# Unit order in a conditioned transformer sequence: lone maxima, the last tree, and where Pool makes the third bf16 parts

## The chip, the cores and the metric

One NeuronCore of a Trainium2 chip runs the whole program. The metric is the device time of one execution in microseconds (us); the median of the runs is compared. TensorE does the matmuls, VectorE (DVE in the rows) and ScalarE (ACT) the element work, Pool (GpSimd) small and side work, and SP issues the DMAs.

## The reference, cut to what matters

The input is x of shape (4, 256, 144) and a conditioning vector per batch element. Three transformer layers follow one another, and then a rotation:

```python
# layer 0, 1, 2:  h = modulate(layernorm(x)); q, k, v = h @ W_qkv + b   (16 heads of 9)
#                 (layer 2 also normalises q and k per head)
#                 x = x + gate * (softmax(q k^T / 3) v) @ W_proj
#                 h = modulate(layernorm(x))
#                 x = x + gate * mlp(h)        (layer 1: 4 experts, the best 2 mixed)
# layer 3:        U = qr(P);  R = expm(skew(silu(c) @ W.T + b))
#                 x = x + ((x U) R - x U) U^T
```

## The kernel before, in words

The work is cut into 12 units: unit u is layer u // 4 for batch element u % 4 with its 256 rows. A unit's main loop has 8 groups, 0 to 7, of two heads each. The program of every engine is written out by hand; engines meet only in semaphores, and each engine runs its own program in order. Three PSUM buffers D and two buffers A are handed round in a fixed order.

While unit u weighs its heads (weights, L1872: scores again, transposed, with the negated row maxima as one more row; ScalarE's exp at L1096; values, L1886), the same loop works for its neighbours: the first scores and row maxima of unit u + 1, the MLP of unit u - 1, the bf16 parts of q and k of unit u + 2, and the first normalisation of unit u + 3. Units 5 to 8 carry the MLP of layer 1 with its four experts in their groups 1 to 5; the program calls this `several(u)`.

*Scores in three bf16 parts.* q and k are cut into three bf16 parts so that bf16 matmuls give nearly f32 scores. The first part is ScalarE's (L951 or L991), the second too (second_casts, L1009), the third is Pool's (third_parts, L820, two instructions in a unit). SP stores each part to DRAM (store_part, L624) and loads it again in the stacked layout that the matmuls want (stack, L555: 24 loads a unit). Unit u + 2's third parts are made in unit u, in group 0 where u + 2 is below 8, in group 4 (`SPREAD_AT + 1`) for units 8 to 11.

*SP's program.* For each unit u, in this order:

```python
for r in range(9 * u - 9, min(9 * u, DR - 1)): skew_row(r)   # L708, units 1 to 7
load_maxima(u + 1)                                           # L713, waits for the copy of nm
store_parts(u + 3); stack_parts(u + 3)                       # L721; each store waits for its part
```

store_parts(u + 3) waits for the parts of unit u + 3, which are made while the other engines are in unit u + 1. weights(u, 0) at the head of a unit waits on TensorE for load_maxima(u).

*Maxima.* The row maxima of unit u + 1 are negated and kept in nm. VectorE reduces every second head from PSUM (maxima, L1315); the others are cast to bf16 by ScalarE (L999), and VectorE reduces them four at a time in a tree (odd_maxima, L1325 and L1327, in groups 4 and 7). A pair of heads which stands alone in its group is a lone one; `scores_at` says at which of three places in a group the pairs go. At the end of group 7 TensorE transposes nm, after some idle matmuls on the identity matrix (keep_clock, L1717), ScalarE copies it (L1016), and SP loads it as one more row of QS (L655).

*Splitting the next input.* cut_input(u + 3) (L1199 to L1202) cuts the remainder columns of the normalised input of unit u + 3 into bf16 parts hS, in group 7; q and k of unit u + 3 wait for it at the end of the unit.

*The QR on the side.* In groups 1 to 7 of units 1 to 8 one Householder step each runs between VectorE (update of Pt at L1364, shuffle, two sums) and Pool (L857 to L866): Pool's last step, L866, releases VectorE's next update. Pool also multiplies weights and gates (L831, L843).

Of the kernel before, what the change touches and what calls it, by code (L numbers as in the profile page):

```python
# [5 lines left out]
def cond_sequence_kernel(nc, t, out):  # L6
# [25 lines left out]
    B, T, C = 4, 256, 144  # L32
# [3 lines left out]
    H, HD = 16, 9  # L36
# [3 lines left out]
    NL, NU = 3, 12  # L40
    NE = 4
    EXPERTS = [1, NE, 1]
# [34 lines left out]
    def scores_at(u, g, i):  # L77


        counts = (0, 2, 1, 2, 1, 1, 1, 0) if mlp_end(u) > 3 else (0, 1, 2, 2, 1, 1, 1, 0)  # L80
        n, first = counts[g], sum(counts[:g])
        done = ((0, 0, 0, 0), (0, 0, 0, 1), (0, 1, 1, 2))[n]
        return range(2 * (first + done[i]), 2 * (first + done[i + 1]))

    ODD_AT = {4: (0, 4), 7: (4, 8)}
    GATED_AT = 2, 6
# [3 lines left out]
    SPREAD_AT = 3  # L90
# [19 lines left out]
    def mlp_end(u):  # L110

        return 1 + EXPERTS[(u - 1) // B] if u >= 1 else 0
# [5 lines left out]
    def norm_at(u):  # L118


        return (5, 6, 6) if several(u) else (3, 4, 5)

    def several(u):
        return mlp_end(u) > 3

# [3 lines left out]
    def idle_at(u):  # L129

        if u <= B:
            return {"s": {(2, 0): 2, (5, 2): 8, (6, 2): 6} if u >= 1 else {}, "t3": 8, "nm": 8, "proj": 0}
        if u <= 2 * B:
            return {"s": {}, "t3": 6 if u == B + 1 else 2, "nm": 6, "proj": 2}
        return {"s": {(1, 2): 4} if u == NU - 2 else {}, "t3": 6, "nm": 4, "proj": 4}


# [108 lines left out]
    with ctx:  # L246
        def sb(name, shape, dt=F32):
            return ctx.enter_context(nc.sbuf_tensor(name, shape, dt))
# [40 lines left out]
        nm = [sb(f"nm{i}", [P, NT, H], BF16) for i in range(2)]  # L289
# [440 lines left out]
        def _(pool):  # L730
# [73 lines left out]
            def deviation(n):  # L804

                pool.wait_ge(var_done, n + 1)
                if n >= 1:
                    pool.wait_ge(xh_ready, NT * n)
                nc.gpsimd.tensor_tensor(rstd[:, :], ve[:, :], mhalf[:, :].to_broadcast([P, NT]),  # L809
                                        ALU.pow).then_inc(rstd_done, 1)  # L810
# [88 lines left out]
            for u in range(NU + 1):  # L899
                if u >= 1:  # L900
                    deviation(LN_ORDER.index((2, u - 1)))
                for g in range(H // 2):
                    if u < NU:
                        for name in rotation_jobs(u, g)[0]:
                            rotation(name)
                    if g == 0 and u + 2 < 2 * B or g == SPREAD_AT + 1 and 2 * B <= u + 2 < NU:
                        if g == 0 and u >= 1:
                            pool.wait_ge(xh_copied, LN_ORDER.index((2, u - 1)) + 1)
                        third_parts(u + 2)
                    if u < NU and g == (GATED_AT[0] if u else GATED_FIRST):  # L910
                        gated_projection(u)
                    if u < NU and g == GATED_AT[1] and EXPERTS[u // B] == 1:
                        gated_mlp(u)
                    if u < NU:
                        for name in rotation_jobs(u, g)[1]:
                            rotation(name)
                    if u + 3 < NU and g == norm_at(u)[0]:
                        deviation(LN_ORDER.index((1, u + 3)))
# [219 lines left out]
        def _(dve):  # L1138
# [78 lines left out]
            def cut_input(u):  # L1217
                used(dve, ("t1", u))
                if u >= 1:
                    written(dve, ("v", u - 1))  # L1220
                cut(hS[0:SR, :], hF[:, :], level[0:SR, 2:3], level[0:SR, 3:4]).then_inc(hs_done, 1)
                dve.wait_ge(hs_done, u + 1)
# [95 lines left out]
            def odd_maxima(u, lo, hi):  # L1318

                for pair in range(lo, hi):  # L1320
                    used(dve, ("s", u, 2 * pair + 1))
                n = T
                while n > T // 4:
                    n //= 2
                    link(nc.vector.tensor_tensor(sc[:, lo:hi, :, 0:n], sc[:, lo:hi, :, 0:n], sc[:, lo:hi, :, n:2 * n],  # L1325
                                                 ALU.max))
                nc.vector.tensor_reduce(nm[u % 2][:, :, HP + lo:HP + hi].rearrange("p n h -> p h n"),  # L1327
                                        sc[:, lo:hi, :, 0:n], AX.X, ALU.max, negate=True).then_inc(nm_done, 1)
# [276 lines left out]
            for u in range(NU + 1):  # L1605
                if u == 1:
                    dve.wait_ge(consts, CONSTS)
                if u >= 1:
                    used(dve, ("proj", u - 1))
                    moments((u - 1) % B)  # L1610
                    if u == NU:
                        rotate_input(1)
                    normalise(ln_no(2, u - 1), (u - 1) % B)
                if u > B and mlp_input_at(u) == (0, 0):
                    cut_mlp_input(u - 1)
                if 2 * B <= u + 2 < NU:
                    variances(u + 2)
                if u > B and mlp_input_at(u) == (0, 1):
                    cut_mlp_input(u - 1)
                for g in range(H // 2):  # L1620
                    if u == g == 0:
                        gate_rows()
                    if u == 0 and g - 1 in ADA_AT:
                        modulation_rows(ADA_AT[g - 1])
                    if g == 2 and u >= 1 and (u - 1) // B != 1:
                        if u == NU:
                            rotate(1)
                        cut_mlp_input(u - 1)
                        if u == NU:
                            rotate_input(2)  # L1630
                            rotate(2)
                    if g == H // 2 - 1 and u + 3 < NU:
                        cut_input(u + 3)
                    for i in range(3):
                        if u + 1 < NU:
                            for h in scores_at(u, g, i)[::2]:
                                maxima(u + 1, h)
                            if i == 0 and g in ODD_AT:
                                odd_maxima(u + 1, *ODD_AT[g])
                        if g == 1 and i == 0 and u >= 1 and (u - 1) // B == 1:  # L1640
                            mlp_gates(u - 1)
                        if g == 2 and i == 1 and 2 * B <= u + 2 < NU:
                            inverse_deviations(u + 2)
                        if i == 0 and u + 3 < NU and g == norm_at(u)[1]:
                            normalise(ln_no(1, u + 3), (u + 3) % B)
                        if i == 0 and u < NU:
                            for name in rotation_jobs(u, g)[0]:
                                if name not in V_JOBS:
                                    rotation(name)
                        if i == 1 and u >= 1:  # L1650
                            for e in mlp_at(u - 1, g)[1]:
                                mixture(u - 1, e)
                    if g == SPREAD_AT and 2 * B <= u + 2 < NU:
                        second_parts(u + 2)
                    if u == 0 and g in REP_AT:
                        modulation(REP_AT[g])
                    if (u, g) in CUT_AT:
                        cut_weights(CUT_AT[u, g])
                    if g == 2 and u == B:
                        dve.wait_ge(qkv_in[2], 16)  # L1660
                        centre(Wqkv[:, 2, 0:2 * C], gm)
                    if g in DIVIDE_AT and u < NU:
                        divide(u, DIVIDE_AT[g])
                    if u < NU:
                        for name in rotation_jobs(u, g)[1]:
                            if name not in V_JOBS:
                                rotation(name)
                    if u + 3 < NU and g == norm_at(u)[0]:
                        norm_1(u + 3)
                if u == NU - 1:  # L1670
                    rotate_input(0)
                if u < NU:
                    divide(u, OG - 1)
                if u == NU - 1:
                    rotate(0)
                if u < NU and several(u):
                    residual(u)
                if u + 3 < 2 * B:
                    second_parts(u + 3)
                if u < NU and not several(u):  # L1680
                    residual(u)
# [551 lines left out]
```

## Time and profile before

| | |
|---|---|
| median of 3 runs | 628.94 us (628.24 to 630.02) |
| profiled execution | 626.47 us, span 623.6 us, mean granted TensorE clock 0.889 |
| busy | PE 498.8 us (80%), DVE 436.0 (70%), ACT 321.3 (52%), POOL 279.9 (45%) |
| units 5, 6, 7, 8, by VectorE's residual | 264.61 to 317.29 to 374.84 to 430.86 to 493.59 us |

Busy shares are means over stages with different limits. The chain of waits follows the work that ended last back through its releasers. In a timeline the bracket at the end of a row is the idle time of that engine before the row, and what ended it.

### The profile page before, as it was taken

What the parts mean: (1) busy time and instruction counts of PE and PEld (TensorE: products, weight loads), DVE (VectorE), ACT (ScalarE), POOL (GpSimd) and SP (SyncE); (2) the same over time, 40 slices, a digit from 0 to 9 for tenths busy, and PEclk for the clock granted to TensorE, in tenths of its full rate; (3) what the DMA queues carried; (4) which work ended last, traced back from release to release, by engine and by line L of the source; (5) the groups of instructions that cost most, each with busy time, mean ns of one, the idle gap of its engine ahead of it and who ended that gap; (6) DMA issues with size and microseconds to landing.
All of it is one profiled execution on the core that took longest, in us unless ns stands there. A gap on an engine that the chain in (4) does not pass through costs nothing.

```text
span 623.6 us, 12203 instructions
## 1 busy us (share of the span) xinstructions
PE 498.8 (80%) x4052; PEld 335.5 (54%) x4052; DVE 436.0 (70%) x1397; ACT 321.3 (52%) x461; POOL 279.9 (45%) x662
## 2 busy tenths in 40 slices
PE   7687777776887688799688878968996887798886
PEld 5453254454564455567456545645674554555554
DVE  7756788788788787864765875686867577655452
ACT  2445536336246355278458727764874284363521
POOL 4540667667467666635425452454436253110100
PEclk9875689789688988789799959988998799998999
DMA  6637337112002011020000110020002002000000
GB/s 175 171 88 220 83 86 209 43 31 67 16 22 68 1 45 44 8 70 12 1 2 2 38 49 2 2 68 21 1 9 78 2 2 73 15 2 2 1 11 28
DMA packets 47519, 29.11 MB, mean 47 GB/s; under 512 B 6036, under 2 KB 45534, under 8 KB 47332
## 3 DMA queue, kind: packets, MB, share of 16 engines
q1 hardware_dynamic: 46486, 27.90, 16.0%
q8 instruction: 32, 0.52, 0.4%
q10 hardware_dynamic: 972, 0.44, 0.3%
q14 instruction: 29, 0.24, 0.1%
HBM read 22.28 MB, written 5.94 MB: 45 GB/s over the span
## 4 chain that ended last, share of the span: by engine, by line
DVE 32%; PE 30%; POOL 18%; issue 14%; ACT 3%; DMA 1%; SPq 1%; POOLq 0%; DVEq 0%; ACTq 0%
PE D L2093 4%; PE A L2070 4%; PE O L1896 3%; DVE Pt L1364 3%; POOL qsc L859 3%; DVE vb L1501 3%; DVE sc L1325 3%; POOL qsc L864 2%; DVE nm L1315 2%; POOL rstd L809 2%; PE D L1793 2%; POOL qsc L863 2%; DVE xh L1249 2%; PE D L2106 2%; POOL qsc L865 2%
## 5 line engine op out<-in xcount | busy, mean ns | idle before, releaser
L1096 ACT ACTIVATE PT<-A 128x1024 f32<-128x1024 f32 x96 | 98.2, 1023 | 55.5 <-PE A L1882 54.9
L1717 PE MATMUL D<-ident 128*128 128x128 f32 x512 | 84.9, 325 | 20.7 <-DVE nm L1315 20.3
L999 ACT CAST sc<-D 128x512 bf16<-128x512 f32 x96 | 56.1, 585 | 75.9 <-PE D L1844 71.4
L1717 PEld LDWEIGHTS D<-ident 128*128 128x128 f32 x512 | 75.6, 231 | 33.3 <-DVE nm L1315 24.2
L857 POOL TENSOR_SCALAR qsc<-vb 64x1 f32<-64x1 f32 x64 | 19.2, 300 | 149.3 <-DVE vb L1501 149.3
L1315 DVE TENSOR_REDUCE nm<-D 128x2 bf16<-128x512 f32 x96 | 66.0, 692 | 15.7 <-PE D L1844 12.2
L2070 PE MATMUL A<-h2T,W 128*128 128x256 f32 (+1 forms) x240 | 73.8, 399 | 1.5 <-ACT G L1031 1.4
L1844 PE MATMUL D<-KS,QS 54*128 54x256 bf16 x352 | 37.2, 290 | 36.5 <-DVE nm L1315 28.4
L1896 PE MATMUL O<-PT,V 128*32 128x256 f32 x768 | 64.4, 458 | 1.0 <-ACT PT L1096 0.5
L1364 DVE SCALAR_TENSOR_TENSOR Pt<-vb,qsc,Pt 64x143 f32<-64x143 f32 (+31 forms) x64 | 34.5, 538 | 32.2 <-POOL qsc L866 32.0
L809 POOL TENSOR_TENSOR rstd<-ve,mhalf 128x2 f32<-128x2 f32 x24 | 16.8, 699 | 77.8 <-DVE ve L1241 77.8
L2070 PEld LDWEIGHTS A<-h2T,W 128*128 128x128 f32 (+1 forms) x240 | 34.4, 182 | 18.4 <-issue 9.5
L2093 PE MATMUL D<-W,G 128*128 128x144 f32 (+1 forms) x320 | 44.3, 287 | 0.0
L2093 PEld LDWEIGHTS D<-W,G 128*128 128x128 f32 (+1 forms) x320 | 40.9, 190 | 3.7 <-issue 0.8
L1882 PE MATMUL A<-QS,KS 55*128 55x256 bf16 x384 | 40.5, 291 | 2.4 <-DMA QS<-nmT 1.2
L859 POOL TENSOR_TENSOR qsc<-qsc,phalf 64x1 f32<-64x1 f32 x64 | 39.0, 609 | 5.3
L1844 PEld LDWEIGHTS D<-KS,QS 54*128 54x128 bf16 x352 | 12.2, 96 | 52.9 <-issue 20.1
L1031 ACT ACTIVATE G<-A 128x1024 f32<-128x1024 f32 (+1 forms) x48 | 33.5, 702 | 12.6 <-PE A L2075 11.6
L864 POOL TENSOR_TENSOR qsc<-qsc,mone 64x1 f32<-64x1 f32 x64 | 36.8, 575 | 5.3
L1896 PEld LDWEIGHTS O<-PT,V 128*32 128x32 f32 x768 | 25.4, 123 | 22.2 <-issue 15.0
L2075 PE MATMUL A<-h2S,W1S 99*128 99x256 bf16 (+1 forms) x120 | 33.1, 276 | 3.4 <-DVE h2S L1202 3.4
L820 POOL TENSOR_TENSOR parts<-r,parts 96x512 bf16<-96x512 f32 (+2 forms) x24 | 23.7, 1007 | 22.4 <-ACT parts L1009 18.3
(284 smaller groups left out, 1034.0 us busy)
## 6 DMA issues: line engine op xcount, KB each, us to landing
parts_scratch<-parts SPq DMA_DIRECT2D x36, 144.0 KB
QS<-parts_scratch SPq DMA_DIRECT2D x144, 36.0 KB
KS<-parts_scratch SPq DMA_DIRECT2D x132, 36.0 KB
W<-in_L_cond_w_dram SPq DMA_DIRECT2D x10, 288.0 KB
gates<-gates_scratch SPq DMA_DIRECT2D x3, 576.0 KB, 6.4
W<-in_L_cond_W_dram SPq DMA_DIRECT2D x1, 1134.0 KB
WF<-in_L_cond_w_dram SPq DMA_DIRECT2D x5, 216.0 KB
x<-in_x_dram SPq DMA_DIRECT2D x4, 144.0 KB, 3.7
```

What stands on the lines that cost most here:

```text
L859: link(nc.gpsimd.tensor_tensor(norm, qsc[:, 0:1], phalf[0:DR, :], ALU.pow))
L864: link(nc.gpsimd.tensor_tensor(g, g, mone[:, :], ALU.pow))
L999: release(nc.scalar.copy(sc[:, h // 2, :, :], D(name)[:, :].rearrange("p (n k) -> p n k", n=NT)), name)
L1096: release(nc.scalar.activation(PT[:, n % NPT, :, :], A(name)[:, :, :], ACT.Exp, scale=SCALE), name)
L1315: release(nc.vector.tensor_reduce(nm[u % 2][:, :, h // 2], D(name)[:, :].rearrange("p (n k) -> p n k", n=NT), AX.X, ALU.max, negate=True), ...
L1364: nc.vector.scalar_tensor_tensor(Pt[:, j + 1:C], vb[:, j + 1:C], w, Pt[:, j + 1:C], ALU.mult, ALU.add).then_inc(qr_done, 1)
L1717: mm(into, ident[:, :], ident[:, :], start=True, stop=True)
L1844: last = mm(d[e][:, k * T:(k + 1) * T], QS[i][rows, h // 2, k * P:(k + 1) * P], KS[i][rows, h // 2, :], start=True, stop=True)
L1882: last = mm(a[:, 2 * e + k, :], KS[i][rows, g, k * P:(k + 1) * P], QS[i][rows, g, :], start=True, stop=True)
L1896: last = mm(O[32 * j:32 * j + 32, :], V[u % 3][:, k, 4 * q + j, :], PT[:, (2 * n + j // 2) % NPT, 2 * (j % 2) + k, :], start=e == 0 and k ...
L2070: mm(o, W1[L][:, e, c * P:c * P + rows], h2T[:, :], start=True, stop=False)
L2093: last = mm(o, G[0:rows, at % 2, c, k * P:(k + 1) * P], w2[0:rows, c, :], start=c == 0, stop=c == FC)
```

## The change

Five edits, all of them for units 5 to 8 (`several(u)`), and the third one for units 6 to 8 alone:

- In group 6 the pair of heads goes to the first of three places (`alone`). On VectorE the lone maximum then stands ahead of the normalisation and the row steps of that group.
- In group 7 cut_input comes after the tree (odd_maxima) and not before it.
- Pool makes the third parts of units 8, 9 and 10 in group 6 of units 6, 7 and 8, after that group's QR step, and not in group 4. Unit 9 still makes those of unit 11 in group 4.
- In unit 8 Pool's gated_mlp goes from group 6 to group 7.
- Ahead of the transposes of the maxima stand 4 idle matmuls and not 6.

```diff
@@ def scores_at(u, g, i)
-        done = ((0, 0, 0, 0), (0, 0, 0, 1), (0, 1, 1, 2))[n]
+        alone = mlp_end(u) > 3 and g > NE + 1
+        done = ((0, 0, 0, 0), (0, 1, 1, 1) if alone else (0, 0, 0, 1), (0, 1, 1, 2))[n]
...
+    def third_at(u):
+        return H // 2 - 2 if several(u) else SPREAD_AT + 1
...
-            return {"s": {}, "t3": 6 if u == B + 1 else 2, "nm": 6, "proj": 2}
+            return {"s": {}, "t3": 6 if u == B + 1 else 2, "nm": 4, "proj": 2}
@@ Pool
-                    if g == 0 and u + 2 < 2 * B or g == SPREAD_AT + 1 and 2 * B <= u + 2 < NU:
+                    if g == 0 and u + 2 < 2 * B or g == third_at(u) and 2 * B <= u + 2 < NU:
...
-                    if u < NU and g == GATED_AT[1] and EXPERTS[u // B] == 1:
+                    if u < NU and g == GATED_AT[1] + several(u) and EXPERTS[u // B] == 1:
@@ VectorE
-                    if g == H // 2 - 1 and u + 3 < NU:
+                    if g == H // 2 - 1 and u + 3 < NU and not several(u):
                         cut_input(u + 3)
                     for i in range(3):
...
                                 odd_maxima(u + 1, *ODD_AT[g])
+                        if i == 0 and g == H // 2 - 1 and u + 3 < NU and several(u):
+                            cut_input(u + 3)
```

## Rows read from the trace of the kernel before

**Rows 1.** The page: the chain that ended last, share of the span by engine

```profile
DVE 32%; PE 30%; POOL 18%; issue 14%; ACT 3%; DMA 1%; SPq 1%; POOLq 0%; DVEq 0%; ACTq 0%
```

**Rows 2.** Waits of SP's queue: engine, line, releaser, us in total, times, longest

```profile
SPq L624 <- POOL parts L820: 16.7, 9, 2.4
```

**Rows 3.** Timeline of SP, unit 6: start us, us, queue, line, operation, output and input, count

```profile
356.22 2.20 SPq L555 DMA_DIRECT2D QS<-parts_scratch  x6
...
365.10 5.40 SPq L700 DMA_DIRECT2D Up<-skew_scratch  x9
370.60 1.33 SPq L655 DMA_DIRECT2D QS<-nmT  x2
```

**Rows 4.** Timeline, end of unit 6: ScalarE's copy of the maxima

```profile
369.47 0.36 ACT L1016 COPY nmT<-D 16x256 bf16<-16x256 bf16 x1 [3.29 <-PE D L1869]
```

**Rows 5.** Timeline, groups 6 and 7 of unit 5: VectorE, and Pool's last step

```profile
306.24 0.62 DVE L1249 TENSOR_SCALAR xh<-x,mv,rstd 128x144 f32<-128x144 f32 x2 [0.82 <-POOL rstd L809]
...
308.16 0.68 DVE L1315 TENSOR_REDUCE nm<-D 128x2 bf16<-128x512 f32 x1
...
309.23 0.29 DVE L1199 CAST cut<-hF 96x256 bf16<-96x256 f32 x1 [0.38 <-ACT hF L938]
...
311.18 0.65 POOL L866 TENSOR_SCALAR qsc<-qsc,below 64x1 f32<-64x1 f32 x1
...
312.75 0.31 DVE L1364 SCALAR_TENSOR_TENSOR Pt<-vb,qsc,Pt 64x105 f32<-64x105 f32 x1
...
314.20 0.45 DVE L1346 STREAM_TRANSPOSE ob<-O 128x256 f32<-128x256 f32 x1 [0.28 <-PE O L1896]
```

**Rows 6.** Timeline, groups 4 and 5 of unit 6: third parts, update, fc2, mixture

```profile
353.06 2.73 PE L2093 MATMUL D<-W,G 128*128 128x144 f32 x20
...
353.53 2.27 POOL L820 TENSOR_TENSOR parts<-r,parts 72x512 bf16<-72x512 f32 x2
353.60 2.32 DVE L1364 SCALAR_TENSOR_TENSOR Pt<-vb,qsc,Pt 64x100 f32<-64x100 f32 x1 [1.39 <-POOL qsc L866]
...
356.70 0.63 DVE L1562 SCALAR_TENSOR_TENSOR acc<-D,cw,acc 128x144 f32<-128x144 f32 x2
```

**Rows 7.** Timeline: Pool's last step of group 6 in units 6, 7 and 8

```profile
367.26 0.65 POOL L866 TENSOR_SCALAR qsc<-qsc,below 64x1 f32<-64x1 f32 x1
...
424.75 0.65 POOL L866 TENSOR_SCALAR qsc<-qsc,below 64x1 f32<-64x1 f32 x1
...
481.45 0.33 POOL L866 TENSOR_SCALAR qsc<-qsc,below 64x1 f32<-64x1 f32 x1
```

**Rows 8.** Timeline, group 7 of unit 8: the split beside Pool's product of weights and gates

```profile
481.67 2.08 DVE L1199 CAST cut<-hF 96x256 bf16<-96x256 f32 x1 [2.06 <-ACT hF L938]
```

**Rows 9.** Timeline, unit 7: the third parts, and the loads of the maxima

```profile
411.03 2.27 POOL L820 TENSOR_TENSOR parts<-r,parts 72x512 bf16<-72x512 f32 x2
...
428.60 1.33 SPq L655 DMA_DIRECT2D QS<-nmT  x2
```

**Rows 10.** Timeline, unit 0: loads of the maxima, and TensorE's first matmul on them

```profile
39.10 1.38 SPq L655 DMA_DIRECT2D QS<-nmT  x2
...
41.65 0.39 PE L1882 MATMUL A<-QS,KS 55*128 55x256 bf16 x4 [1.17 <-DMA QS<-nmT]
```

**Rows 11.** Timeline: TensorE's first matmuls of units 7, 8 and 9, transposes of unit 7

```profile
375.75 0.39 PE L1882 MATMUL A<-QS,KS 55*128 55x256 bf16 x4
...
377.83 0.44 PE L1766 MATMUL D<-ident,xh 128*128 128x128 f32 x2 [1.05 <-DVE xh L1249]
...
431.77 0.39 PE L1882 MATMUL A<-QS,KS 55*128 55x256 bf16 x4
...
494.51 0.39 PE L1882 MATMUL A<-QS,KS 55*128 55x256 bf16 x4
```

**Rows 12.** Busy time by stretch, end of unit 6: us, PE, PEld, DVE, ACT, POOL, PEclk, DMA

```profile
369.00:373.10 4.10, 4.04 (x24) 2.25 (x25) 2.46 (x11) 0.36 (x1) 2.85 (x8) 0.51 0.01 2
373.10:376.00 2.90, 2.90 (x24) 2.21 (x22) 1.09 (x5) 1.31 (x3) 0.00 (x0) 1.00 0.03 6
```

## The prediction, made before the change was run

> **What bounds the kernel now.** The page comes first: its chain of work that ended last is shared out among VectorE, TensorE and Pool, with no engine above a third of the span [rows 1]. So a stage is bound by whoever ends last there, and the stages the change touches have to be read one at a time. For a change that moves a step, the view to read next is that of the waits, and there the waits of the DMA queue's own engine, SP. It shows that SP waits for Pool's third parts in the store at L624, nine times, the longest 2.4 us [rows 2]. So the third view is the timeline of SP alone, over one unit [rows 3]. The reader is to see there that SP works back to back and in the order of its program. The stacking loads start at 356.22 and are followed at 365.10 by nine row loads for the skew matrix, which end at 370.50; at 370.60 the two loads of the maxima go out. Their data had been ready since 369.83 [rows 4]. What released them was therefore the place in the queue and not the data. The program of SP says why: store_parts(8), stack_parts(8), the skew rows, load_maxima(7). And weights(7, 0), the first thing TensorE does in unit 7, waits for load_maxima(7). So already now the third parts of unit 8, made in unit 6, stand ahead of the start of unit 7 in one queue.
>
> **The edits on VectorE.** In units 5 to 8 the lone maximum of group 6 goes ahead of the normalisation, whose wait for Pool is 0.82 us, while a maximum takes 0.68 [rows 5]: it fits in the wait and costs nothing; if its scores were late it would cost its 0.68. In unit 5, VectorE then comes to the end of the row steps at 308.16 instead of spending 0.68 on the maximum there and waiting for hF until 309.23. From 309.23 to 312.75 it does the split and the tree, 3.52 us. Tree first, from 308.16, both end at 311.68. Next is the update of Pt, which needs Pool's last step (L866), and that ends at 311.83. So the update moves from 312.75 to 311.83, and the division behind it, which also lost 0.28 to TensorE's values [rows 5], by 0.92 + 0.28 = 1.2 us, since the values, behind earlier maxima, come earlier too. Unit 5 has no moved third parts: **-1.2 us**. Zero is the other end, if TensorE's projection is then held by its q and k products. The two fewer idle matmuls ahead of the maxima stand beside this tree: nothing either way, unless the clock falls over it.
>
> **The third parts leave group 4.** In unit 6 Pool works on them from 353.53 to 355.80, and VectorE's update of Pt, begun at 353.60, takes 2.32 us [rows 6] where the same line takes 0.31 in unit 5 [rows 5]. So 2.0 us go. But next on VectorE is the mixture, which started at 356.70 and needs fc2 of TensorE, which ends at 353.06 + 2.73 = 355.79; with 0.04 for the handover the mixture can start at 355.83 [rows 6]. The gain up to group 6 is 0.87 us in unit 6; I take the same for unit 7 and none for unit 8.
>
> **What the moved step takes with it.** In group 6 the third parts follow Pool's last step of that group. That ends at 367.91 in unit 6, 425.40 in unit 7 and 481.78 in unit 8 [rows 7]. Less the 0.87 in units 6 and 7, and with 2.27 for the third parts, they end at 369.31, 426.80 and 484.05.
>
> Pool and VectorE get in each other's way. Beside the split and the tree, L866 took 0.65 in units 6 and 7, against 0.33 in unit 8 [rows 7], where VectorE had stood idle until 481.67 [rows 8]. In group 5 it was VectorE that had to wait, until both of Pool's instructions were over [rows 6]. The Trainium skill has the rule in its page "SBUF — State Buffer" (section "Who interferes with whom"): whichever of VectorE and Pool takes the ports they share first keeps them for its whole instruction, and the other is blocked. By that rule VectorE's split, now behind the tree, could hold up each third-part instruction (rival 1), and the update could slip in between Pool's two, after some 1.15 us; the row shows 2.32, so I go by the row: once started, the third parts take their 2.27.
>
> Now the queue: before, from their end at 355.80 to the loads of the maxima at 370.60 were 14.80 us in unit 6 [rows 3, 6], and from 413.30 to 428.60 15.30 us in unit 7 [rows 9]; all of it is the last store, the stacking loads and the skew rows. These still have to be issued between the two. Unit 8 has no skew rows: 365.10 - 355.80 = 9.30 us. So the loads of the maxima go out at 384.11, 442.10 and 493.35. From the issue to TensorE's first matmul on the data is 41.65 - 39.10 = 2.55 us, the one place where TensorE waits for them now [rows 10]. TensorE could start unit 7, 8 and 9 at 386.66, 444.65 and 495.90, where it started at 375.75, 431.77 and 494.51 [rows 11]: 10.91, 12.88 and 1.39 us later. All gains in units 6 to 8 beyond the 0.87 lie behind this wait and are worth nothing.
>
> Part of it is taken in by a wait that TensorE had anyway. Before, it ended the first pair of transposes at 378.27, 2.52 us after the unit's first matmul, 1.05 of which it waited for the normalised rows [rows 11]; after the long wait these are ready, and 1.47 us of work are left. That is at full clock. After an idle of some 10 us I expect the lower level: in the end of unit 6, behind a far shorter one, the granted clock was 0.51 for 4.1 us and then 1.00 [rows 12], the 1.2 and the 2.4 GHz level. At the lower level the 1.47 are 2.94. So the start of unit 7 is late by 10.91 - 2.52 + 2.94 = **11.3** (9.9 at full clock), that of unit 8 by 12.88 + 0.42 = **13.3** (11.8), and unit 9, which had no such wait there, by 1.39, and with 4.1 us at half rate by 2.05 more: **3.4** (1.4).
>
> The other readers of the moved step are not late. ScalarE's q and k work at the unit's end comes after 369.31, and the scores of unit 8 in group 1 of unit 7 need stacking loads that are issued 5.4 us ahead of the maxima. The other move in unit 8, Pool's product of weights and gates in group 7, falls in the same shadow; it is nothing, or its 1.79 us of the split (2.08 against 0.29) [rows 5, 8] go, hidden.
>
> Sum: -1.2 + 11.3 + 13.3 + 3.4 = **+26.8 us** (at full clock -1.2 + 9.9 + 11.8 + 1.4 = +21.9). Against the profiled execution's 626.47 that is 653.3; the median of the runs is 628.94, 2.47 above it, and I put the sum on the median: **655.7 us**.
>
> **Rivals.**
> 1. The third parts are held up by VectorE's split: two instructions that lose 0.32 us each in three units, +1.9, 657.6 us. For it the 0.65 of L866 [rows 7]; against it, the split ends about when the third parts start, and the update of Pt did not get past them in unit 6 [rows 6]. Chance 0.08.
> 2. The clock stays low for the unit's first groups: 5 us more at half rate after each of the three waits, 2.5 each, +7.5: 663 us. For it, 0.51 over 4.1 us though TensorE was busy in it [rows 12]; against it, it did rise at 373.1. Chance 0.07.
> 3. The queue drains faster: if half of the 14.80, 15.30 and 9.30 was waiting for transfers and not issuing, 19.7 us less (the unit 9 term then below zero is hidden): about 638 us. Against it, 14.80 and 15.30 are nearly the same in two units, which looks like issuing. Chance 0.05.
> 4. The other side: faster. The one mechanism would be that SP's loads of the maxima are not held. It decides at the third parts' end: unit 7's loads must land by 375.75, so the third parts would have to end by 375.75 - 2.55 - 14.80 = 358.4; on Pool they come 10.9 us later. Were it so, the tree ahead of the split brings 1.2 us in each of four units, the emptied group 4 0.87 twice, unit 8's split 1.8, together 8.3, of which the third parts, now on the update of group 7, take up to 2.0 back in three units: about 5 net, 624 us. Chance 0.04.
> 5. The moved step is not the one SP waits for, and only unit 5's order counts: 627.7 us. The diff moves this very call: chance 0.02.
>
> **How the numbers follow.** The forecast, 655.7 us, has 0.74, with a range of its own from 649 (full clock, 650.8, and some error of the queue) to 660. The range 646 to 663 holds it and rivals 1 and most of 2; outside stay 3 to 5, some 0.11, and a part of 2. A measurement of this kernel tells 0.3%, 1.9 us, from no change. Slower by more than that are the forecast and rivals 1 to 3, 0.94; within it rival 5, 0.02; faster rival 4, 0.04.
>
> **What would show it.** Right: in units 6 and 7 SP's last store, stacking loads and skew rows stand behind the third parts of group 6, the loads of the maxima follow some 15 us after those, and TensorE's largest wait in the trace is new: its first scores of units 7 and 8 for the maxima's DMA, some 10 to 12 us each, with a clock of 0.5 behind it. The update of Pt in group 5 of units 6 and 7 takes 0.3 and the mixture starts with the end of fc2; the tree of unit 5 ends some 2.5 us sooner. Wrong: loads of the maxima that go out next to their copy in units 6 and 7, or a unit 7 that starts on time.

## The result, and the profile after the change

The changed kernel takes **665.39 us** (median of 4 runs, 664.64 to 666.81) against 629.48 (628.24 to 630.50) for the kernel before on the same chip: a ratio of **1.0574 (95% interval 1.0547 to 1.0602)**, 35.9 us slower. The forecast was 655.7 us with a range of 646 to 663. The direction and the place were right; the size was not, and the time lies above the range.

The profiled execution of the changed kernel took 664.64 us, 38.2 us more than that of before. In what follows line numbers are those of the changed kernel, which stand 4 to 6 higher than before: L820 is now L824, L624 is L628, L655 is L659, L1364 is L1368, L1882 is L1888; in the rows of the experiments they stand a few lines off again.

The page first: its span and busy times, and its chain of waits by engine.

```profile
span 662.2 us, 12175 instructions
...
PE 513.0 (77%) x4036; PEld 344.4 (52%) x4036; DVE 434.7 (66%) x1397; ACT 322.2 (49%) x461; POOL 281.1 (42%) x662
...
PE 37%; DVE 26%; POOL 14%; issue 12%; SPq 7%; DMA 2%; ACT 2%; POOLq 0%; DVEq 0%; ACTq 0%
```

Two things are new against [rows 1]. SP's queue (SPq), 1% of the chain before, has 7%, some 46 us of 662.2. And TensorE is busy for 513.0 us where it was 498.8, though it has 16 instructions fewer: the same matmuls ran longer. The mean granted clock is 0.847, before 0.889.

The next view is the waits, as in [rows 2]: engine, line, releaser, us in total, times, longest.

```profile
SPq L628 <- POOL parts L824: 59.0, 9, 16.9
...
PE A L1888 <- DMA QS<-nmT: 30.2, 4, 11.4
```

SP's wait for the third parts was 16.7 us with a longest of 2.4; now it is 59.0 with a longest of 16.9. And TensorE waits for the maxima's DMA in four places, 30.2 us in all. Where the first of the new waits, ahead of unit 7, comes from is seen in SP's timeline of unit 6, to be laid beside [rows 3] (start us, us, queue, line, operation, output and input, count). Its first row holds three stores, the last of which waits for Pool:

```profile
345.84 22.95 SPq L628 DMA_DIRECT2D parts_scratch<-parts  x3
368.88 2.20 SPq L559 DMA_DIRECT2D QS<-parts_scratch  x6
...
377.76 5.40 SPq L704 DMA_DIRECT2D Up<-skew_scratch  x9
383.26 1.33 SPq L659 DMA_DIRECT2D QS<-nmT  x2
```

and in the timeline of the same unit on the other engines, beside [rows 4, 6, 11]:

```profile
365.02 0.36 ACT L1020 COPY nmT<-D 16x256 bf16<-16x256 bf16 x1 [0.93 <-PE D L1875]
...
366.20 2.26 POOL L824 TENSOR_TENSOR parts<-r,parts 72x512 bf16<-72x512 f32 x2
366.34 2.24 DVE L1368 SCALAR_TENSOR_TENSOR Pt<-vb,qsc,Pt 64x98 f32<-64x98 f32 x1 [0.75 <-POOL qsc L870]
...
385.77 0.61 PE L1888 MATMUL A<-QS,KS 55*128 55x256 bf16 x4 [10.76 <-DMA QS<-nmT]
...
457.87 0.61 PE L1888 MATMUL A<-QS,KS 55*128 55x256 bf16 x4 [11.38 <-DMA QS<-nmT]
...
527.92 0.61 PE L1888 MATMUL A<-QS,KS 55*128 55x256 bf16 x4 [7.45 <-DMA QS<-nmT]
```

The maxima were copied at 365.38, 4.5 us sooner than before. But the third parts end at 368.46, SP's last store, its stacking loads and its skew rows follow on that, and the loads of the maxima go out at 383.26, 14.80 us behind the third parts, just as before. TensorE starts units 7, 8 and 9 after waits of 10.76, 11.38 and 7.45 us.

What the forecast did not foresee stands behind these waits, in the busy time by stretch (columns as in [rows 12]: us, PE, PEld, DVE, ACT, POOL, PEclk, DMA). Unit 7:

```profile
377.77:385.77 8.00, 0.00 (x0) 0.00 (x1) 0.00 (x0) 0.00 (x0) 0.00 (x0) 0.50 0.05 13
385.77:389.77 4.00, 4.00 (x22) 3.14 (x26) 0.29 (x1) 2.09 (x4) 0.00 (x0) 0.50 0.01 4
389.77:393.77 4.00, 4.00 (x23) 2.73 (x20) 1.68 (x4) 1.44 (x3) 0.00 (x0) 0.50 0.00 0
393.77:397.77 4.00, 4.00 (x15) 2.47 (x16) 2.59 (x17) 2.08 (x3) 0.00 (x0) 0.50 0.00 0
397.77:401.77 4.00, 3.54 (x21) 1.97 (x20) 1.74 (x8) 2.88 (x4) 2.63 (x8) 0.94 0.01 2
```

TensorE is busy without a gap from 385.77, and yet the granted clock is 0.50, the 1.2 GHz level, for 12 us, and only then goes up to the 2.4 GHz level. In unit 8 it stays there for about 15 us, in unit 9 for about 7:

```profile
457.80:461.80 4.00, 3.93 (x22) 3.07 (x26) 0.23 (x1) 2.04 (x3) 0.00 (x0) 0.50 0.00 0
...
465.80:469.80 4.00, 4.00 (x16) 2.91 (x16) 1.70 (x11) 1.25 (x3) 0.00 (x0) 0.50 0.00 0
470.00:474.00 4.00, 4.00 (x19) 2.02 (x17) 2.44 (x13) 2.13 (x4) 1.94 (x6) 0.58 0.00 0
```

### The profile page after: what moved, and what is told of

The parts are those of the page before. It is cut to its first block, busy times and chain, and to the rows that moved or that the text cites. A ratio compares the mean times of both kernels' runs of the same rounds, so it can differ in the third digit from the quotient of the medians.

```text
span 662.2 us, 12175 instructions
## 1 busy us (share of the span) xinstructions
PE 513.0 (77%) x4036; PEld 344.4 (52%) x4036; DVE 434.7 (66%) x1397; ACT 322.2 (49%) x461; POOL 281.1 (42%) x662
## 4 chain that ended last, share of the span: by engine, by line
PE 37%; DVE 26%; POOL 14%; issue 12%; SPq 7%; DMA 2%; ACT 2%; POOLq 0%; DVEq 0%; ACTq 0%
PE A L2076 8%; PE D L2099 7%; SPq L559 4%; PE O L1902 3%; DVE nm L1319 3%; DVE vb L1505 2%; POOL qsc L863 2%; PE D L1723 2%; PE A L2081 2%; POOL rstd L813 2%; POOL qsc L868 2%; PE D L1850 2%; DVE Pt L1368 2%; DVE xh L1253 2%; DVE sc L1329 2%
## 5 line engine op out<-in xcount | busy, mean ns | idle before, releaser
L1723 PEld LDWEIGHTS D<-ident 128*128 128x128 f32 x496 | 73.5, 231 | 33.7 <-DVE nm L1319 21.5
L2076 PE MATMUL A<-h2T,W 128*128 128x256 f32 (+1 forms) x240 | 83.8, 441 | 1.0 <-ACT G L1035 0.7
L1888 PE MATMUL A<-QS,KS 55*128 55x256 bf16 x384 | 41.4, 297 | 30.7 <-DMA QS<-nmT 30.2
L1368 DVE SCALAR_TENSOR_TENSOR Pt<-vb,qsc,Pt 64x143 f32<-64x143 f32 (+31 forms) x64 | 33.9, 530 | 32.1 <-POOL qsc L870 31.9
L2076 PEld LDWEIGHTS A<-h2T,W 128*128 128x128 f32 (+1 forms) x240 | 38.8, 204 | 20.9 <-issue 14.2
L868 POOL TENSOR_TENSOR qsc<-qsc,mone 64x1 f32<-64x1 f32 x64 | 38.7, 604 | 5.3
L1888 PEld LDWEIGHTS A<-QS,KS 55*128 55x128 bf16 x384 | 12.0, 97 | 55.0 <-DMA QS<-nmT 31.7
L2081 PE MATMUL A<-h2S,W1S 99*128 99x256 bf16 (+1 forms) x120 | 36.1, 301 | 4.0 <-DVE h2S L1206 4.0
```

Of the source, the lines that this page charges most:

```text
L868: link(nc.gpsimd.tensor_tensor(g, g, mone[:, :], ALU.pow))
L1723: mm(into, ident[:, :], ident[:, :], start=True, stop=True)
L1888: last = mm(a[:, 2 * e + k, :], KS[i][rows, g, k * P:(k + 1) * P], QS[i][rows, g, :], start=True, stop=True)
L2076: mm(o, W1[L][:, e, c * P:c * P + rows], h2T[:, :], start=True, stop=False)
L2081: last = mm(o, W1S[L][:, e, c * P:c * P + rows], h2S[:, :], start=False, stop=True)
```

## Where the 37.9 us lie

The start of each group of weights on TensorE (L1888 here, L1882 before) is a mark that both traces have. Its time after less its time before, in the two profiled executions, gives the loss up to that point, and the steps between the marks can be set beside the forecast's own terms:

| stretch | mark at its end, after - before | step | forecast |
|---|---|---|---|
| up to the start of unit 6 | -1.27 | -1.27 | -1.2 |
| unit 6, and the wait ahead of unit 7 | +10.02 | +11.29 | +10.91 |
| unit 7, groups 0 and 1 | +13.88 | +3.86 | +0.42 |
| unit 7, groups 2 to 7, and the wait ahead of unit 8 | +26.10 | +12.22 | +12.88 |
| unit 8, groups 0 and 1 | +31.40 | +5.30 | +0.42 |
| unit 8, groups 2 to 7, and the wait ahead of unit 9 | +33.41 | +2.01 | +1.39 |
| unit 9, groups 0 to 2 | +38.15 | +4.74 | +2.05 |
| the rest | +37.92 | -0.23 | 0 |

The three waits come to 25.5 us where 25.2 were forecast. The groups behind them lose 13.9 us where 2.9 were forecast. These 11.0 us are the miss in the profiled executions (37.9 less 26.8 is 11.1; by the medians it is 35.9 less 26.8, 9.1). Of the 4.74 in unit 9, 1.6 come in group 2 and do not belong to the wait: the kernel with the reordered queue below, which does not wait there, loses 1.57 us at the same mark. The experiments had to show two things: that the queue really is the whole cause, and that the clock really is what the groups behind the waits lose.

## The experiments

The kernel before ran on the same chip beside each: 628.32 us beside the third parts back, the third parts alone, the skew rows and the shorter rows of idle matmuls, 629.18 beside the other four. "After" in a diff is the changed kernel.

### The third parts back in group 4, all other edits kept

```diff
 def third_at(u):
-    return H // 2 - 2 if several(u) else SPREAD_AT + 1
+    return SPREAD_AT + 1
```

> The changed kernel with the third parts back in group 4; its other edits stay. Theory (the moved step holds SP's queue): TensorE's waits for the loads of the maxima (10.8, 11.4 and 7.5 us) and the low clock behind them are gone, and only what the other edits bring is left, 0.8 us in unit 5 and as much in the next three: 623 to 630 us. Rival (the order of tree and split, or the lone maximum, costs the time at the ends of the units): most of the 36 us stay, above 640 us.

Measured: **618.3 us** (616.51 to 620.59, 6 runs), ratio 0.9842 (0.9815 to 0.9870). The loss is gone, so it hangs on the third parts' place; and there is a gain, larger than expected: the edits that are left bring 10 us. This is the fastest version of the study, ahead of both kernels. Why its gain is larger is taken up by the last two runs.

### The third parts moved, all else as before

```diff
+def third_at(u):
+    return H // 2 - 2 if several(u) else SPREAD_AT + 1
...
-    ... g == SPREAD_AT + 1 and 2 * B <= u + 2 < NU:
+    ... g == third_at(u) and 2 * B <= u + 2 < NU:
```

> The kernel before with one edit, the third parts in group 6 of units 6, 7 and 8. Theory (queue): nearly the whole loss, 662 to 670 us; a little more than the full change, as the third parts end later behind the old order. Rival (order of VectorE's work): under 645 us.

Measured: 658.72 us (656.93 to 660.83), ratio 1.0476 (1.0437 to 1.0516), a little below what was expected. The edit alone makes 30 of the 36 us. TensorE waits 9.86 and 9.07 us for the maxima's loads ahead of units 7 and 8 and not ahead of unit 9. There, in the old order, the split (L1202) takes 4.30 us beside Pool's third parts and its product, TensorE stands for 4.78 us at the transposes of the maxima, and the loads have landed when it comes to unit 9. Its windows behind the first two waits:

```profile
389.97:393.97 4.00, 4.00 (x22) 3.13 (x26) 0.29 (x1) 2.10 (x4) 0.00 (x0) 0.51 0.02 4
393.97:397.97 4.00, 4.00 (x35) 2.81 (x28) 2.75 (x8) 2.03 (x4) 0.00 (x0) 1.00 0.00 0
459.33:463.33 4.00, 4.00 (x22) 3.14 (x26) 0.29 (x1) 2.10 (x4) 0.00 (x0) 0.50 0.01 4
463.33:467.33 4.00, 4.00 (x35) 2.64 (x31) 2.54 (x7) 1.44 (x3) 0.00 (x0) 0.50 0.00 0
467.33:471.33 4.00, 4.00 (x15) 2.84 (x16) 1.73 (x12) 1.32 (x3) 0.00 (x0) 0.50 0.00 0
```

After 9.86 us of waiting the clock is low for 4 us, as the forecast had it from [rows 12]; after 9.07 us it is low for 12. Groups 0 and 1 lose 0.33 us in the first case and 4.19 in the second, against the kernel before. So the 4 us of the forecast do occur, but they are not the rule, and the length of the wait does not tell which comes. From the start of unit 6 on the marks lose 30.2 us here and 39.2 in the changed kernel. Of the 9.0 between them 3.5 are groups 0 and 1 of unit 7, with their shorter stretch of low clock, and 6.8 lie between group 7 of unit 8 and group 3 of unit 9.

### SP's queue put in another order, the third parts left in group 6

SP stores and stacks the first two parts of units 8 to 10, then issues the skew rows and the loads of the maxima, and only then stores and stacks the third part.

```diff
+            def parts_around_maxima(u):
...
+                for p in range(2):
+                    store_part(u, p)
+                for p in range(2):
+                    stack_part(u, p)
+                skew_rows(u - 2)
+                load_maxima(u - 1)
+                store_part(u, 2)
+                stack_part(u, 2)
```

> The changed kernel with its third parts in group 6, but in SP's program for units 8, 9 and 10 the order is: stores and stacking loads of the first two parts, skew rows, loads of the next unit's maxima, and only then the store and the stacking loads of the third parts. Theory (only the place in SP's queue costs the time, not that the third parts are late for anyone): all of the 36 us come back and the gains of the other edits show, 616 to 626 us. Rival (the third parts themselves are late for the scores of the next unit or for ScalarE): above 635 us.

Measured: 624.69 us (620.60 to 626.40, 9 runs), ratio 0.9931 (0.9896 to 0.9966). SP's timeline of unit 6 in this kernel:

```profile
363.02 5.41 SPq L704 DMA_DIRECT2D Up<-skew_scratch  x9
368.53 1.33 SPq L659 DMA_DIRECT2D QS<-nmT  x2
371.46 0.30 SPq L628 DMA_DIRECT2D parts_scratch<-parts  x1
```

The loads go out at 368.53 and not at 383.26, TensorE's wait for the maxima's DMA is down to one of 1.0 us in unit 0, where it stood before too [rows 10], and all that the change had lost against the kernel before comes back, with the third parts still made in group 6. This shows the mechanism: what delayed TensorE was the place of the maxima behind the third parts in one queue, not that the third parts were late for their own readers. It stays some 6 us behind the first experiment, where the third parts are in group 4. The marks place that at the ends of units 6, 7 and 8: from group 7 to the next unit's start this kernel loses 3.6, 3.1 and 1.9 us on the first experiment, 8.6 in all. VectorE's update of Pt in group 7 stands there beside the third parts, in unit 6 for 2.24 us against 0.31. As SP's order differs too, this is read from the traces and not shown by a run.

### The skew rows issued earlier

The skew rows are 5.4 us of the queue between the third parts and the maxima. Here 13 a unit go out from unit 1 on, so that units 6 and 7 have none.

```diff
-                    for r in range(9 * u - 9, min(9 * u, DR - 1)):
+                    for r in range(min(13 * u - 13, DR - 1), min(13 * u, DR - 1)):
```

> The changed kernel with SP's skew rows all loaded in units 1 to 5 (13 in a unit), so that the nine of unit 6 and the nine of unit 7 (5.4 us each) no longer stand between the third parts and the loads of the maxima. Theory (queue): the waits at the head of units 7 and 8 shrink by 5.4 us each, that of unit 9 stays: 654.6 us, 652 to 656. Rival (the maxima's loads are late for another reason than what stands ahead of them in the queue): 664 to 667 us.

Measured: 650.73 us (648.66 to 652.33), ratio 1.035 (1.0317 to 1.0383), 14.7 us less than the changed kernel and below the range that was expected. Against the same marks as above, from group 7 to the next unit's start 6.67 us are lost ahead of unit 7 instead of 12.1, and 8.85 ahead of unit 8 instead of 14.2: 5.4 less each, what the rows take in the queue. TensorE's first scores of unit 7:

```profile
377.53 1.33 SPq L659 DMA_DIRECT2D QS<-nmT  x2
...
380.03 0.61 PE L1888 MATMUL A<-QS,KS 55*128 55x256 bf16 x4 [5.65 <-DMA QS<-nmT]
```

So what the skew rows take in the queue passes one to one into TensorE's wait. Of the 3.9 us beyond these 10.8, 2.9 are at the lower clock of unit 7, whose groups 0 and 1 lost 0.97 us here and 3.86 in the changed kernel; the last 1.0 stays open.

### TensorE kept at work through the wait

Idle matmuls on the identity stand ahead of the wait for the maxima in units 7, 8 and 9, 38, 38 and 26 of them, and in a second kernel 52, 50 and 29. They do nothing for the result; they leave SP and the third parts as they are.

```diff
-                if g == 0:
-                    pe.wait_ge(nm_in[i], 2 * 16 * (u // NQ + 1))
                 name = ("e", u, g)
                 a = a_take(name)
+                if g == 0:
+                    keep_clock(a[:, 0, 0:P], {7: 38, 8: 38, 9: 26}.get(u, 0))
+                    pe.wait_ge(nm_in[i], 2 * 16 * (u // NQ + 1))
```

> The changed kernel with idle matmuls ahead of the wait at the head of units 7 and 8 (38) and 9 (26), which fill the wait and do not lengthen it. Theory that the low clock behind the waits costs some 14 us of the 36 (3.9, 5.3 and 4.7 us in the first groups of units 7, 8 and 9): 651 to 657 us, granted clock near 1.0 in the first 5 us of unit 7. Rival (those first groups are slow because ScalarE and VectorE start cold, in work order and not in clock): 664 to 667 us though the clock is up.

> As the run with idle matmuls ahead of the waits, with 52, 50 and 29 of them, so that less than 1 us of idle is left in each wait. There the idle left (3.9, 3.3 and 1.0 us) still let the clock fall in units 7 and 8 and not in unit 9. Theory (clock): units 7 and 8 keep it now too, some 5 us less than that run, 651 to 654 us, granted clock 1.00 in the first 4 us of units 7, 8 and 9. Rival: no less than 657 us.

Measured: 657.80 us (652.58 to 658.97) for the shorter rows of matmuls, ratio 1.0448 (1.0407 to 1.0489); 653.67 us (652.95 to 658.51) for the longer ones, ratio 1.0413 (1.0361 to 1.0466). Two views, the timeline of TensorE at the start of unit 7 and the busy time in the stretch behind it, with 38 idle matmuls:

```profile
375.81 7.64 PE L1723 MATMUL A<-ident 128*128 128x128 f32 x67
387.34 0.61 PE L1889 MATMUL A<-QS,KS 55*128 55x256 bf16 x4 [3.88 <-DMA QS<-nmT]
```

```profile
387.34:391.34 4.00, 4.00 (x22) 3.14 (x26) 0.29 (x1) 2.10 (x4) 0.00 (x0) 0.50 0.00 0
```

and the same two with 52:

```profile
375.81 9.54 PE L1723 MATMUL A<-ident 128*128 128x128 f32 x84
386.99 0.39 PE L1889 MATMUL A<-QS,KS 55*128 55x256 bf16 x4 [1.64 <-DMA QS<-nmT]
```

```profile
386.99:390.99 4.00, 4.00 (x38) 2.95 (x38) 1.34 (x4) 3.31 (x6) 0.00 (x0) 1.00 0.00 0
```

With 38, 3.88 us of idle time were left and the clock was low behind them all the same, against the expectation; with 52, 1.64 were left, more than the expected 1, and it was not. In unit 8 the two kernels left 3.26 and 1.77 us, and the clock was 0.50 for 12 us and more behind the first and 1.00 behind the second. That fits a time of the shorter rows above the expected 651 to 657. In the second kernel groups 0 and 1 of units 7 and 8 each win 1.3 us on the kernel before (the mark goes from +11.24 to +9.94 and from +23.29 to +21.98), where the changed kernel lost 3.86 and 5.30: at full clock the late start is partly taken in, as the forecast's full-clock sum had it (by 1.05). The start of unit 7 is no earlier for it (+11.24, against +10.02). So the low clock is worth 665.39 - 653.67 = **11.7 us** of the change's loss, by two kernels that differ in the idle matmuls alone. It may be 1.3 us more, as these matmuls also held the start of unit 9 (below).

### Pool's product of weights and gates back in group 6 of unit 8

Edited from the first experiment, the fastest version:

```diff
-                    if u < NU and g == GATED_AT[1] + several(u) and EXPERTS[u // B] == 1:
+                    if u < NU and g == GATED_AT[1] and EXPERTS[u // B] == 1:
```

> The changed kernel with the third parts back in group 4 and Pool's product of weights and gates of unit 8 back in group 6. Theory (in group 6 that product blocks VectorE's next operation on two SBUF inputs, which was 1.8 us of the split before): 1 to 2 us above the run with only the third parts back, 619 to 621 us. Rival (the tree now stands there and hides it): the same time within 0.5 us.

Measured: 620.76 us (617.92 to 622.84), ratio 0.9864 (0.9830 to 0.9898), an interval that overlaps that of the first experiment; the spans of the profiled executions are 616.2 and 616.3 us. By the times this is inconclusive: the median lies 2.5 us above that of the first experiment, within the spread. The traces do show an effect at the place of the edit. In group 7 of unit 8 VectorE's update of Pt takes 1.80 us with the product beside it and 0.30 without, and from there to the start of unit 9 this kernel is 1.5 us behind; in the units after that the first experiment loses as much again. This edit is not where the 10 us come from.

### The split ahead of the tree again

Also from the first experiment:

```diff
-                    if g == H // 2 - 1 and u + 3 < NU and not several(u):
+                    if g == H // 2 - 1 and u + 3 < NU:
                         cut_input(u + 3)
...
-                        if i == 0 and g == H // 2 - 1 and u + 3 < NU and several(u):
-                            cut_input(u + 3)
```

> The changed kernel with the third parts back in group 4 and the split ahead of the last tree, as before the change. Theory (the tree first fills VectorE's wait for hF and lets the maxima go out earlier, 0.8 us in each of units 5 to 7 and more in unit 8): 620 to 625 us. Rival (the gain of the run with the third parts back comes from the lone maxima and the product alone): the same time within 0.5 us.

Measured: 628.12 us (626.58 to 631.43, 12 runs), ratio 0.9985 (0.9959 to 1.0012). The whole gain is gone: with the split first, the other edits together are worth nothing that can be told. The tree ahead of the split is worth 9 to 10 us, more than expected. VectorE's timeline at the end of unit 5 in this kernel, and TensorE's:

```profile
311.75 0.29 DVE L1203 CAST cut<-hF 96x256 bf16<-96x256 f32 x1 [0.99 <-ACT hF L942]
...
313.43 1.21 DVE L1329 TENSOR_TENSOR sc<-sc 128x1024 bf16<-128x1024 bf16 x2
314.67 0.69 DVE L1331 TENSOR_REDUCE nm<-sc 128x8 bf16<-128x512 bf16 x1
...
315.50 0.27 PE L1873 MATMUL D<-identb,nm 128*16 128x128 bf16 x1 [2.35 <-DVE nm L1331]
```

The same place with the tree first (the first experiment, 2.1 us ahead at the start of this group):

```profile
308.58 1.14 DVE L1329 TENSOR_TENSOR sc<-sc 128x1024 bf16<-128x1024 bf16 x2
309.75 0.69 DVE L1331 TENSOR_REDUCE nm<-sc 128x8 bf16<-128x512 bf16 x1
310.36 0.28 DVE L1203 CAST cut<-hF 96x256 bf16<-96x256 f32 x1
...
310.99 0.28 PE L1875 MATMUL D<-identb,nm 128*16 128x128 bf16 x1
```

With the split first, VectorE stands idle for 0.99 us until hF comes, the tree stands behind the split, and TensorE stands for 2.35 us at the transposes of the maxima, with the values and the q and k products queued behind. With the tree first that wait is gone. Over the whole program the two kernels' waits there are (TensorE's line, releaser, us in total, times, longest), with the split first:

```profile
PE D L1873 <- DVE nm L1331: 19.2, 9, 3.6
```

and with the tree first:

```profile
PE D L1875 <- DVE nm L1331: 10.0, 5, 2.8
```

Between the marks of group 7 and of the next unit's start the two kernels differ by 2.27, 2.00, 2.48 and 2.00 us in units 5 to 8: 8.75 in all, and at no other mark of these units by more than 0.8.

## Why the prediction was wrong, by its own steps

**What it had right.** The third parts end where the sum put them, behind the last step of group 6 (368.46 in unit 6; forecast 369.31). The queue between them and the loads of the maxima kept its length: 14.80, 15.46 and 10.03 us against 14.80, 15.30 and 9.30, and with the loads out at 383.26 TensorE starts at 385.77, 2.51 us later, where the forecast had 2.55 from [rows 10]. The three waits cost 25.5 us against 25.2. Group 5's update of Pt in unit 6 takes 0.32 us [rows 6 has 2.32] and the mixture starts 0.03 us after the end of fc2; from the start of unit 6 to its group 7 the marks win 0.82 us, forecast 0.87.

**The step that failed: the low clock.** The forecast took one stretch, 4.1 us at 0.51 [rows 12], as the length of the low clock after each wait, and got 4.9 us out of it (26.8 less the 21.9 at full clock). Measured are 11.7. In units 7 and 8 the forecast even charged the low clock with no more than one pair of transposes, 1.47 us. The clock stayed at 0.50 for about 12, 15 and 7 us, with TensorE busy throughout. Rival 2, the clock low through the first groups, named this and came nearest, at 663 us; it had a chance of 0.07, on the argument that the clock did rise at 373.1. But that stretch followed an idle time far shorter than 10 us, as the forecast itself says (1.13 us), and it is only the end of a longer one. In the trace of before, in the columns of [rows 12], the clock is low from 359.4 on:

```profile
359.40:363.40 4.00, 2.22 (x20) 0.94 (x19) 2.97 (x12) 0.58 (x1) 1.61 (x4) 0.50 0.35 99
363.40:367.40 4.00, 3.75 (x19) 2.91 (x18) 3.42 (x13) 1.92 (x3) 2.81 (x8) 0.50 0.23 67
367.40:369.00 1.60, 0.54 (x3) 0.24 (x2) 1.53 (x4) 0.00 (x0) 0.51 (x1) 0.50 0.02 0
```

So it stayed at 0.50 for some 13.7 us in all, idle times among them, and did not rise over 4.00 us in which TensorE was busy for 3.75. The forecast read the last 4.1 us as the whole, and made them the measure for three stretches behind long waits. With both durations open, 4 us and the whole of the first groups, the rival should have had a chance near the forecast's own, and the range should have reached past it.

**What else is missing from the sum.** At full clock the forecast had +21.9 us; the kernel with the longer idle matmuls stands at 653.67 - 629.18 = 24.5. With the 6.8 us of the clock (11.7 less 4.9) that makes 9.4, against a miss of 9.1 by the medians. The largest part of these 2.6 us is in the start of unit 9, 3.7 us after that of before from group 2 of unit 8 on, against 1.4; two causes are seen in its trace. The loads of the maxima went out at 516.32, so that with 2.55 us TensorE could have started unit 9 at 518.87; it did at 520.15, when the last idle matmul was done, which is 1.3 us. And the third parts, counted from the mark of group 6, ended 1.15 us later than forecast: beside the tree and the split in their new order, two of Pool's steps of that group took 1.22 and 0.76 us where they had taken 0.55 each before. That holds in the changed kernel too, where the third parts of unit 8 are late by 1.17 us.

**The tree, mis-sized, but hidden.** The forecast followed the end of VectorE's own work in unit 5 (the update of Pt and the division) and priced the tree's new place at 1.2 us a unit, 4.8 in four. What it left out was TensorE's wait at the transposes of the maxima, with the values behind it: some 2.2 us a unit. In the changed kernel little of this is seen, as forecast: in units 6 to 8 an earlier end only makes the wait for the loads longer (the maxima were copied at 365.38 and lay there until 383.26). In unit 5, which has no moved third parts, group 7 brought 0.77. There the transposes came 2.4 us sooner than before, counted from the group's first weights, but the values behind them took 1.91 us instead of 1.02, as the granted clock was 0.50 over them (310 to 312 us) and 1.00 before (312 to 314 us). The timeline of before:

```profile
312.98 0.22 PE L1869 MATMUL D<-identb,nm 128*16 128x128 bf16 x1 [1.23 <-DVE nm L1327]
...
313.09 1.02 PE L1896 MATMUL O<-PT,V 128*32 128x256 f32 x13
```

and of after:

```profile
310.07 0.28 PE L1875 MATMUL D<-identb,nm 128*16 128x128 bf16 x1
...
310.25 1.91 PE L1902 MATMUL O<-PT,V 128*32 128x256 f32 x13
```

The -1.27 at the start of unit 6 is not all gain: the mark stood at -0.86 at the start of unit 5 already, ahead of any edit, which is drift between two executions. Unit 5 itself brought 0.4 us where 1.2 were forecast, so that the agreement at this mark is luck.

**The other rivals.** The split did not hold up the third parts (2.26 us for the two instructions, before 2.27): rival 1 is out. It was VectorE's update of group 7 that took 2.24 us beside them and ended only after Pool's second instruction, as in [rows 6]. The Trainium skill, "SBUF — State Buffer", section "Who interferes with whom", has whoever takes the shared ports first keep them for its whole instruction, with the other blocked. With the first of Pool's two instructions (1.15 us) the row agrees; the update stood for the second as well. Rival 3 falls with the measured queue, 14.80, 15.46 and 10.03 us, and rival 5 with the first experiment. Rival 4, the gain when the loads of the maxima are not held, is what happened once the queue was reordered: 624.69 us. That this is near its 624 is in part luck: the tree was worth 8.75 us and not 4.8, and at the ends of units 6 to 8 the kernel with the third parts in group 6 lost 8.6 us on the one with them in group 4, where the rival had up to 6.0.

## What to carry to other kernels

A step that moves later takes with it all that stands behind its wait in an in-order queue, so count that queue from its new end: 14.8 us of stores, stacking loads and skew rows went from hidden to the path, and reordering the queue alone gave back the whole loss against the kernel before. Price a long new wait of TensorE with what follows it: here the clock added nearly half as much again as the waits themselves, and a range has to hold both a short recovery and one that lasts through the next groups. And try the edits of a bundle one by one: this one held a loss of some 46 us (the marks of the changed kernel and of the first experiment, +37.9 and -8.0), where the same move alone costs the kernel before 30, and a gain of 8 to 10, and the gain alone (618.3 us) beats both kernels.

## What the runs showed of the chip that was not expected

- After a wait of some 7 to 11 us TensorE ran at the lower clock for 4 us (the second experiment, unit 7), 7 (the changed kernel, unit 9), 12 or 15 us (the same, units 7 and 8), busy without a gap each time. What decides between them stays open: 9.86 us of waiting gave 4, 9.07 gave 12, and 3.26 (38 idle matmuls, unit 8) gave 12 as well.
- Idle stretches of 1.64 and 1.77 us at a unit's start, behind a long row of idle matmuls, left the clock at 1.00; behind 3.88 us it was 0.50.
- Less idle time on TensorE at a unit's end may also have a share in the tree's 10 us: the median of the mean granted clock is 0.895 with the tree first and 0.878 with the split first. No run takes that apart.
